# A third group of layer 1 split in high and low parts: the middle one, made early and taken last

### What is the reference?

```python
e = jnp.stack([tbl_0[ids[:, 0]], ..., tbl_39[ids[:, 39]]], axis=1)   # 1024 x 40 x 16
x, outputs = e, []
for k in (k0, k1, k2):          # (128,40,40), (128,128,40), (128,128,40)
    x = jnp.einsum('bhd,bmd,ohm->bod', x, e, k)
    outputs.append(jnp.sum(x, axis=-1))
h = jnp.concatenate([jnp.concatenate(outputs, axis=1), dense_ctx], axis=1)
h = jnp.maximum(h @ W_top1 + b_top1, 0.0)
h = jnp.maximum(h @ W_top2 + b_top2, 0.0)
y = h @ W_top3
```

### What does the change do?

Group 4 becomes the third split group, from the fifth quad on. The pairs of groups that are multiplied in one instruction are cut otherwise, so that group 4 is alone and third; it is multiplied at slot 1, copied to its high part at slot 4, subtracted to its low part at slot 6, and taken by PE as the last of the seven steps, at slot 11. The buffer of the low weights shares the memory of the float32 weights of the groups that are split, which are not read any more by then.

```diff
-PAIRS = ((0, 2), (2, 4), (4, 6), (6, 7))
+PAIRS = ((0, 2), (2, 4), (4, 5), (5, 7))
+PAIR_OF = [i for i, (first, end) in enumerate(PAIRS) for g in range(first, end)]
...
-SPLIT_FROM, SPLIT_GROUPS = 5, PAIRS[0][1]
+SPLIT_FROM, SPLIT_PAIRS = 5, (PAIRS[0], PAIRS[2])
+SPLIT_ORDER = (0, 1, 2, 3, 5, 6, 4)
+SPLIT_PLACE = {g: k for k, g in enumerate(g for first, end in SPLIT_PAIRS for g in range(first, end))}
+SPLIT_GROUPS = len(SPLIT_PLACE)
+K0_LOWS_AT = {(4 * SPLIT_FROM - 6, 9): 0, (4 * SPLIT_FROM - 4, 1): 1}
...
-FRONT = {"first": (-17,), "pair": (-14, -1, 2, 5), "layer1": (1, 3, 5, 7, 8, 10, 11), "scalars": (17,),
-         "ec": (17,), "x1_high": (12,), "x1_low": (13,), "z1": (14,), "rows_high": (-9,), "rows_low": (-6,)}
+FRONT = {"first": (-17,), "pair": (-14, -1, 1, 3), "layer1": (1, 3, 5, 7, 8, 10, 11), "scalars": (17,),
+         "ec": (17,), "x1_high": (12,), "x1_low": (13,), "z1": (14,), "rows_high": (-9, 4), "rows_low": (-6, 6)}
...
-        k0s = sb("k0s", [GP, GROUPS, P])
+        k0s, k0l = shared("k0s", [GP, GROUPS, P])
         k0h = sb("k0h", [GP, SPLIT_GROUPS, P], F32R)
-        k0l = sb("k0l", [GP, SPLIT_GROUPS, P], F32R)
...
+                g = SPLIT_ORDER[step] if n >= SPLIT_FROM else step
+                pe.wait_ge(pair_ready, len(PAIRS) * v + PAIR_OF[g] + 1)
...
+                if n >= SPLIT_FROM and g in SPLIT_PLACE:
+                    k = SPLIT_PLACE[g]
+                    i = 0 if g < SPLIT_PAIRS[0][1] else 1
+                    pe.wait_ge(k0l_ready, i + 1)
+                    pe.wait_ge(rows_low_ready, len(SPLIT_PAIRS) * (n - SPLIT_FROM) + i + 1)
+                    high = rows_high[:, g - SPLIT_PAIRS[i][0], :]
+                    nc.tensor.matmul(x1_ps[:], k0h[:, k, :], high, start=start, stop=False)
+                    nc.tensor.matmul(x1_ps[:], k0l[:, g, :], high, start=False, stop=False)
+                    nc.tensor.matmul(x1_ps[:], k0h[:, k, :], rows_low[n % 2][0:GP, g, :], start=False, stop=stop)\
...
+            def take_rows(v, i):                      # ACT
+                first, end = SPLIT_PAIRS[i]
+                act.wait_ge(pair_ready, len(PAIRS) * v + PAIRS.index(SPLIT_PAIRS[i]) + 1)
+                act.wait_ge(l1_step, GROUPS * v + (SPLIT_PAIRS[0][1] if i else 0))
+                nc.scalar.copy(rows_high[:, 0:end - first, :], rotated[n % 2][0:GP, first:end, :]).then_inc(rows_high_ready, 1)
...
+            def take_rows(v, i):                      # DVE
+                first, end = SPLIT_PAIRS[i]
+                dve.wait_ge(rows_high_ready, len(SPLIT_PAIRS) * (n - SPLIT_FROM) + i + 1)
+                nc.vector.tensor_tensor(rows_low[n % 2][0:GP, first:end, :], rotated[n % 2][0:GP, first:end, :],
+                                        rows_high[:, 0:end - first, :].bitcast(F32),
+                                        ALU.subtract).then_inc(rows_low_ready, 1)
```

More of the change, by code:

```diff
@@ L200, in cin_tower @@
         rows_low = [late_low, rotated_late]
-        rows_high = sb("rows_high", [GP, SPLIT_GROUPS, QC], F32R)
-        k0s = sb("k0s", [GP, GROUPS, P])
+        rows_high = sb("rows_high", [GP, max(end - first for first, end in SPLIT_PAIRS), QC], F32R)
+        k0s, k0l = shared("k0s", [GP, GROUPS, P])
         k0h = sb("k0h", [GP, SPLIT_GROUPS, P], F32R)
-        k0l = sb("k0l", [GP, SPLIT_GROUPS, P], F32R)
         x1h = [sb(f"x1h{i}", [P, QC], F32R) for i in range(2)]
@@ L551, in scalars, with layer1 @@
                 ins.then_inc(scalars_turned, 1)
-            def layer1(v, g):
+            def layer1(v, step):
                 n, at, cols = UNITS[v]
-                pe.wait_ge(pair_ready, len(PAIRS) * v + g // 2 + 1)
-                if g == 0 and v:
+                g = SPLIT_ORDER[step] if n >= SPLIT_FROM else step
+                pe.wait_ge(pair_ready, len(PAIRS) * v + PAIR_OF[g] + 1)
+                if step == 0 and v:
                     pe.wait_ge(z1_out, v)
@@ L560, in layer1 @@
                         pe.wait_ge(upper_out, grams)
[L561 to L566, removed]
+                start, stop = step == 0, step == GROUPS - 1
+                if n >= SPLIT_FROM and g in SPLIT_PLACE:
[7 more added lines that the diff above has]
+                    nc.tensor.matmul(x1_ps[:], k0h[:, k, :], rows_low[n % 2][0:GP, g, :], start=False, stop=stop)\
                         .then_inc(l1_step, 1)
@@ L569, in layer1 @@
                 nc.tensor.matmul(x1_ps[:, at:at + cols], k0s[:, g, :], rotated[n % 2][0:GP, g, at:at + cols],
-                                 start=(g == 0), stop=(g == GROUPS - 1)).then_inc(l1_step, 1)
+                                 start=start, stop=stop).then_inc(l1_step, 1)
             def layer2(kind, b, c, met=set()):
@@ L716, in copy_first @@
                 nc.scalar.copy(f_ps[0:GP, 0:cols], rotated[n % 2][0:GP, FIRST, at:at + cols]).then_inc(first_copied, 1)
-            def take_rows(v):
+            def take_rows(v, i):
                 n, at, cols = UNITS[v]
-                act.wait_ge(pair_ready, len(PAIRS) * v + 1)
-                act.wait_ge(l1_step, GROUPS * (v - 1) + SPLIT_GROUPS)
-                nc.scalar.copy(rows_high[:], rotated[n % 2][0:GP, 0:SPLIT_GROUPS, :]).then_inc(rows_high_ready, 1)
+                first, end = SPLIT_PAIRS[i]
+                act.wait_ge(pair_ready, len(PAIRS) * v + PAIRS.index(SPLIT_PAIRS[i]) + 1)
+                act.wait_ge(l1_step, GROUPS * v + (SPLIT_PAIRS[0][1] if i else 0))
+                nc.scalar.copy(rows_high[:, 0:end - first, :], rotated[n % 2][0:GP, first:end, :]).then_inc(rows_high_ready, 1)
             def take_scalars(v):
@@ L828, in _ @@
                         elif name == "rows_high":
-                            take_rows(v)
+                            take_rows(v, i)
                     if (b, u) == (4, 0):
                         act.wait_ge(k0_ready, 1)
-                        nc.scalar.copy(k0h[:], k0s[:, 0:SPLIT_GROUPS, :]).then_inc(k0h_ready, 1)
+                        for first, end in SPLIT_PAIRS:
+                            last = nc.scalar.copy(k0h[:, SPLIT_PLACE[first]:SPLIT_PLACE[end - 1] + 1, :], k0s[:, first:end, :])
+                        last.then_inc(k0h_ready, 1)
                     if (b, u) in HIGHS_AT:
@@ L885, in take_x1 @@
                                         x1h[n % 2][:, at:at + cols].bitcast(F32), ALU.subtract).then_inc(x1l_ready, 1)
-            def take_rows(v):
+            def take_rows(v, i):
                 n, at, cols = UNITS[v]
-                dve.wait_ge(rows_high_ready, n - SPLIT_FROM + 1)
-                nc.vector.tensor_tensor(rows_low[n % 2][0:GP, 0:SPLIT_GROUPS, :], rotated[n % 2][0:GP, 0:SPLIT_GROUPS, :],
-                                        rows_high[:].bitcast(F32), ALU.subtract).then_inc(rows_low_ready, 1)
+                first, end = SPLIT_PAIRS[i]
[3 more added lines that the diff above has]
+                                        ALU.subtract).then_inc(rows_low_ready, 1)
             def take_z1(v):
@@ L979, in _ @@
                         elif name == "rows_low":
-                            take_rows(v)
-                    if (b, u) == (4, 4):
+                            take_rows(v, i)
+                    if (b, u) in K0_LOWS_AT:
+                        first, end = SPLIT_PAIRS[K0_LOWS_AT[b, u]]
                         dve.wait_ge(k0h_ready, 1)
-                        nc.vector.tensor_tensor(k0l[:], k0s[:, 0:SPLIT_GROUPS, :], k0h[:].bitcast(F32), ALU.subtract)\
-                            .then_inc(k0l_ready, 1)
+                        dve.wait_ge(l1_step, GROUPS * (SPLIT_FROM + 1))
+                        rows = slice(SPLIT_PLACE[first], SPLIT_PLACE[end - 1] + 1)
+                        nc.vector.tensor_tensor(k0l[:, first:end, :], k0s[:, first:end, :], k0h[:, rows, :].bitcast(F32),
+                                                ALU.subtract).then_inc(k0l_ready, 1)
                     if (b, u) in LOWS_AT:
```

### Where does the old version spend its time?

One profiled execution on the slowest core, in us unless ns is written; L12 is line 12 of the kernel. 1 busy time (PEld: TensorE's weight loads), 2 busy tenths in 40 slices (PEclk: granted clock), 3 DMA queues, 4 the chain that ended last, 5 costly groups with the idle time before them and its releaser, 6 DMA issues.

```text
span 1263.1 us, 20895 instructions
## 1 busy us (share of the span) xinstructions
PE 1232.6 (98%) x5536; PEld 947.2 (75%) x5536; DVE 1021.1 (81%) x2975; ACT 883.1 (70%) x2837; POOL 996.5 (79%) x843
## 2 busy tenths in 40 slices
PE   2999999999999999999999999999999999999999
PEld 1776777777778777777777777777778877787777
DVE  4888788888875888989883898888886689878973
ACT  4666777777756777777873778777774777758872
POOL 7878898888875889988884898888886688856640
PEclk9999999999999999999999999999999999999999
DMA  6423632233330233332221332222233022331000
GB/s 181 92 69 87 155 69 58 64 72 72 72 72 3 72 72 73 72 72 69 57 50 42 72 70 60 45 57 64 69 72 72 16 63 68 72 70 55 4 1 1
DMA packets 130303, 81.37 MB, mean 64 GB/s; under 512 B 91255, under 2 KB 98935, under 8 KB 130056
## 3 DMA queue, kind: packets, MB, share of 16 engines
q1 hardware_dynamic: 119794, 77.27, 25.2%
q0 software_dynamic: 10240, 2.64, 2.3%
q10 hardware_dynamic: 150, 0.12, 0.0%
HBM read 73.42 MB, written 3.94 MB: 61 GB/s over the span
## 4 chain that ended last, share of the span: by engine, by line
PE 92%; DVE 2%; POOL 2%; issue 1%; DMA 1%; ACT 1%; ACTq 0%; SPq 0%; DVEq 0%; POOLq 0%
PE y_dve L590 12%; PE y_act L590 11%; PE y_dve L591 11%; PE y_dve L592 11%; PE y_act L591 11%; PE y_act L592 11%; PE x_ps L569 11%; PE g_ps L634 6%; PE g_ps L620 2%; POOL sums L520 1%; DVE acc L919 1%; PE f_ps L620 1%; PE x_ps L564 1%; PE x_ps L565 1%; PE x_ps L566 1%
## 5 line engine op out<-in xcount | busy, mean ns | idle before, releaser
L751 ACT ACTIVATE scaled<-y_act,ec 128x128 f32<-128x128 f32 x2556 | 724.1, 386 | 310.3 <-PE y_act L592 309.1
L919 DVE SCALAR_TENSOR_TENSOR acc<-y_dve,ec,acc 128x128 f32<-128x128 f32 x2052 | 567.1, 345 | 124.9 <-PE y_dve L592 124.7
L520 POOL TENSOR_TENSOR sums<-sums,scaled 128x512 f32<-128x512 f32 x383 | 518.6, 1354 | 84.7 <-ACT scaled L751 57.1
L480 POOL DMA_INDIRECT e<-in_table,ids_all x320 | 307.4, 961 | 58.2 <-issue 23.7
L590 PE MATMUL y_dve<-k1h,x1h 128*128 128x512 f32 x641 | 295.6, 461 | 1.2 <-DVE x1l L884 1.0
L590 PE MATMUL y_act<-k1h,x1h 128*128 128x512 f32 x639 | 281.7, 441 | 1.4 <-issue 0.8
L591 PE MATMUL y_dve<-k1l,x1h 128*128 128x512 f32 x641 | 250.7, 391 | 0.0
L592 PE MATMUL y_dve<-k1h,x1l 128*128 128x512 f32 x641 | 250.0, 390 | 0.0
L591 PE MATMUL y_act<-k1l,x1h 128*128 128x512 f32 x639 | 249.8, 391 | 0.0
L592 PE MATMUL y_act<-k1h,x1l 128*128 128x512 f32 x639 | 249.2, 390 | 0.0
L520 POOL TENSOR_TENSOR sums<-scaled 128x512 f32<-128x512 f32 x128 | 166.7, 1302 | 77.8 <-ACT scaled L751 73.0
(11 more groups left out here) (144 smaller groups left out, 872.6 us busy)
## 6 DMA issues: line engine op xcount, KB each, us to landing
rotated<-e_rows SPq DMA_DIRECT2D x93, 560.0 KB
rotated<-e_rows SPq DMA_DIRECT2D x93, 80.0 KB
e<-in_table,ids_all POOLq DMA_INDIRECT x320, 6.5
ebd<-ec SPq DMA_DIRECT2D x256, 10.0 KB
G<-in_k_t SPq DMA_DIRECT2D x5, 512.0 KB, 5.7
k<-in_k_t SPq DMA_DIRECT2D x1, 2560.0 KB, 16.4
e_rows<-e SPq DMA_DIRECT2D x31, 80.0 KB, 2.4
e_rows<-e SPq DMA_DIRECT2D x31, 40.0 KB, 2.5
```

The costliest lines, as they stand in the source:

```text
L480: pool.indirect_dma_start(e[n % 3][:, g * D:(g + 1) * D], None, table, bass.IndirectOffsetOnAxis(ap=ids_all[:, n, g:g + 1], axis=0))\
L520: nc.gpsimd.tensor_tensor(into, first, scaled[:, i % RING, :], ALU.add).then_inc(sum_step, 1)
L751: ins = nc.scalar.activation(scaled[:, i % RING, k * P:(k + 1) * P], y_act[i % YA][:, k * P:(k + 1) * P], ACT.Copy, scale=ec[n % 4][:, j, ...
L919: nc.vector.scalar_tensor_tensor(out=into, in0=made, scalar=ec[n % 4][:, j, m:m + 1], in1=into if c else seed, op0=ALU.mult, op1=ALU.add). ...
```

### How long did it take before?

| what | value |
| --- | --- |
| time, median of 3 runs | 1265.22 us (1264.93 to 1265.46) |
| the profiled execution's own time / its span | 1264.83 us / 1263.1 us |
| PE busy | 1232.6 us, 98% |
| DVE busy | 1021.1 us, 81% |
| ACT busy | 883.1 us, 70% |
| POOL busy | 996.5 us, 79% |
| PE's share of the chain that ended last | 92% |
| granted PE clock | 9 or more tenths in all 40 slices, mean 1.00 |
| ACT copy into rows_high, 120x1024, x27 | median 1065 ns |
| layer 1, float32 step (L569), records | x354, two for each matmul |

### What was expected?

PE, busy 98% of the span, was taken as the bound: 1265.2 us less 4.3 us saved gives 1260.9 us, and a small part of the gain lost makes 1261.4 us, range 1260.2 to 1264.4 us.

### Did it help?

The edit hardly moved the run time (+0.43%).

The changed kernel takes 1270.86 us (median of 5 runs, 1269.94 to 1271.56) against 1265.22 us for the kernel before (5 runs, 1264.77 to 1266.03). The ratio is 1.0043, with a 95% interval of 1.0033 to 1.0054: 5.6 us slower. The forecast was 1261.4 us, with a range of 1260.2 to 1264.4 us.

What follows compares the result with a forecast made beforehand.

Steps and rivals of the forecast that it cites:

- What PE saves: Group 4's step, 27 quads from the fifth on: three float32r matmuls replace one float32 matmul, saving 0.16 us each, 4.3 us in all.
- 1.03 us fits on average: VectorE's added subtraction, 1.03 us a quad, fits its 73.8 us of waits for PE, some 3.9 us for each of 19 quads.
- The size of the term: VectorE's new subtraction for group 4 was taken as half of a 2.05 us subtraction, 1.03 us a quad.
- PE hardly waits: Outside the start PE hardly waits: at most 1.8 us for layer 1's sums, late three times by up to 1.0 us.
- The strongest way to the other side: VectorE's 1.03 us reaches the gram matmuls undamped; PE waits 0.26 us a quad, 7.0 us in all, giving 1267.9 us; slower: 0.07.

### Why was the prediction wrong?

**The main cause.** The change makes the kernel 5.6 us slower because VectorE's new subtraction for group 4 lies in the stretch of its work that PE waits for in nearly every quad: from the block seeded with GpSimd's sums to the sum over layer 1, which the gram matmuls need. It takes 1.57 us there, most of it held up by one of GpSimd's sums, and only some 1.2 us had room. The time from the transposes, the last work of PE ahead of the gram matmuls, to the gram matmuls grew from 0.30 to 0.75 us in a typical quad, 9.4 us over the span, against some 4.3 us saved on PE. With the gram matmuls one slot later and everything else of the change kept, it takes 1259.93 us; with the subtraction cut to 16 columns, 1261.48 us; as changed, 1270.86 us.

**What PE saves was right.** The forecast read 0.16 us a quad from two distances of starts, 1.09 us for a float32 step and 0.93 us for one of three float32r matmuls, and 4.3 us in all. In the changed kernel the step takes 0.92 us. With the gram matmuls one slot later in both kernels, the quad takes 34.92 us with two split groups and 34.755 us with three: 0.165 us.

**The step that failed: "1.03 us fits on average".** The forecast put the new work against 73.8 us of VectorE's idle time over 700 us, 3.9 us for each quad. This idle time is real, but the average hides where it lies. The two quads with layer 3 in that stretch of the trace have 15.0 and 15.1 us of it; an ordinary quad has 2.7 us, and of these 1.53 us come just behind the gram matmuls, when the sum is done, and 0.24 us ahead of the seed. Between the seed and the sum VectorE was idle for 1.03 us, 0.95 us of it in one gap, and 1.22 us of the new work found room. Whatever goes beyond that comes out as time: cutting the subtraction from 1.57 to 1.31 us shortened the quad by 0.28 us, from 1.31 to 1.06 us by 0.17 us, and bringing it to 0.68 us by no more.

**The size of the term was wrong too: 1.57 us, not 1.03 us.** Half of a 2.05 us instruction was taken, as if its time went with its columns. Most of the 1.57 us is not work but a wait inside the instruction. The subtraction at slot 6 starts about 1.0 us before one of GpSimd's sums ends, and it takes 1.57 us with 512 columns, 1.31 us with 256 and 1.06 us with 16. At slot 8, where it starts as GpSimd's sum ends, 512 columns take 0.68 us. In all 25 quads where a sum of GpSimd was under way when the subtraction at slot 6 started, it ended 0.55 to 0.56 us after that sum with 512 columns, 0.28 to 0.29 us with 256 and 0.03 to 0.04 us with 16. The Trainium skill, in "SBUF — State Buffer", section "Who interferes with whom", says that a VectorE instruction with two inputs in SBUF contends with a GpSimd instruction that reads SBUF; of the ports that the two engines share it says that they are an exclusive lock, and that issue order decides who blocks. By that rule the traces agree.

The halved instruction had the same wait in it, and the trace before the change shows it. It takes 1.92 to 2.12 us where a sum of GpSimd is under way at its start (26 of 27 quads), and in each it ends 1.09 us after that sum; it takes 1.21 us in the one quad where none is:

```profile
480.90 2.06 DVE L890 TENSOR_TENSOR rotated_late<-rotated,rows_high 120x1024 fp32r<-120x1024 f32 x1
...
1111.96 1.21 DVE L890 TENSOR_TENSOR rotated_late<-rotated,rows_high 120x1024 fp32r<-120x1024 f32 x1
```

With 1.03 us the change would have about fitted, by the threshold between 1.06 and 1.31 us in these runs, and ended near 1261 us, by this estimate. The run with 16 columns, at 1.06 us, is the nearest to such a case, and took 1261.48 us. So the forecast fell on both sizes together, that of the subtraction and that of the room: 1.03 us would have fitted into the real room of 1.22 us, and 1.57 us into the 3.9 us that were assumed.

**"PE hardly waits" was wrong as well.** The waits listed 1.8 us for the sum over layer 1 and the forecast called it late three times. In fact the gram matmuls started 0.25 us after the sum's end in nearly every quad before the change too, and 0.30 us behind the transposes, where 0.15 us is possible. In an ordinary quad no wait is listed, since the transposes' records last past the gram's start (500.41 + 0.43 = 500.84 us, against 500.71 us), and it cost little: with the gram matmuls one slot later and nothing else changed, the kernel before gains 0.06 us a quad. But nothing was left to take up a later sum: with the change VectorE's stretch is 0.28 us longer, and the quad 0.30 us. PE's 98% busy and 92% of the chain hid this second chain; after the change GpSimd and VectorE have 47% of the chain between them and PE 38%.

**The strongest way to the other side was named, too weakly.** It was the wait of the gram matmuls for the sum, priced at 0.26 us a quad and 1267.9 us in all; it measured 0.45 us a quad and 1270.86 us. It was called undamped and yet priced at a quarter of the added work, for which no reason was given, and the kernel coming out slower was given a chance of 7%. One look at the sum's end beside the gram's start in an ordinary quad, 500.46 and 500.71 us, beside 0.15 us from the transposes to the gram where nothing is waited for, would have shown that there was no margin.

**ScalarE's wait costs nothing.** ScalarE stands 2.1 us a quad before its copy of group 4, since VectorE has not made the product yet. It does so just as long in the kernel of 1259.93 us and in that of 1261.48 us. The new pairs and the new order are innocent too: with them, and group 4 not split, the kernel takes 1265.68 us and the quad 34.98 us, as before.

### What carries over to other kernels?

Ask of work added to an engine with idle time not whether it fits on average, but whether it fits between the last thing that the engine waits for and the next thing that somebody waits for; read the end of the one and the start of the other from the timeline of one ordinary period. A period in which a consumer always starts the same short time after its producer is pinned, even if no wait is listed. Before halving an instruction's time with its columns, look at what ran beside it: the same subtraction took 0.68 or 1.57 us by two slots of placement. And where such a producer cannot be made earlier, moving its consumer one chunk later can be worth more than the change itself: here 10.9 us, from 1270.86 to 1259.93 us. Without the change the same move was worth 2.4 us.

### What did the hardware show beside it?

**A blocked instruction shows as a long one, not as an idle engine.** VectorE's wait for GpSimd is inside the record of the subtraction (120x16 in 1.07 us, and in 0.16 us where no sum of GpSimd is under way), so neither the waits nor the idle times show it.

**The block works the other way round too, on sums and gathers.** A sum of GpSimd that starts 1.1 us into the 2.05 us subtraction takes 2.09 to 2.12 us (26 quads of the kernel before), against a median of 1.30 us for all its sums. After 150 us into the changed kernel, 23 of GpSimd's indirect gathers overlap one of these subtractions, and they take 1.23 to 1.24 us; the others have a median of 0.96 us. With the subtraction two slots later, 18 of 21 that overlap it take 1.35 to 1.40 us. With 256 columns all 23 start only some 0.14 us before the subtraction's end, and take 0.96 to 0.97 us. The gather at the end of the subtraction at slot 6, in GpSimd's timeline of the changed kernel, with the one before it:

```profile
492.70 0.96 POOL L488 DMA_INDIRECT e<-in_table,ids_all  x1
...
496.54 1.24 POOL L488 DMA_INDIRECT e<-in_table,ids_all  x1
```

That a two-input subtraction holds up a gather's issue was not expected, and here it cost no time: the kernel of 1259.93 us has these longer gathers as well.
